# Four changes between the routed experts and the heads of a two-layer vision tower

## What was changed

There are four parts. The outputs of the last two expert steps, not only the last one, are added to the sums by products with a 0/1 matrix, the table is read after ten scatters, and its near and far half are added on VectorE before they are turned. The third norm is done image by image, between these products and the query products. The last rows of the first image move from the loop over heads into the second image's query and key products; those of the second image are spread over more heads. The values of each head stand beside 16 columns of ones, so that the output product gives the row sums, and the exponentials have no `accum_out`.

```diff
         hnm = sb("hnm", [P, 4, 2])
-        hsum = sb("hsum", [P, NB, NG, 2, HPQ])
         hinv = sb("hinv", [P, NB, NG, 2, HPQ])
...
+        values = [over("values0", [P, 3, NH, PAIR], wb_at + 8256),
+                  v[:, :, :, :].rearrange("p b t d -> p (b t d)").rearrange("p (t n c) -> p t n c", t=3, n=NH)]
+        assert NB * 3 * D == 3 * NH * PAIR and 8256 + 4 * 3 * NH * PAIR <= 4 * WE
...
             def get_sums():
-                sp.wait_ge(sem("sums_out"), 16 * (NT - 1))
+                sp.wait_ge(sem("xturn_mm"), NT)
+                sp.wait_ge(sem("score_done"), NT)
+                sp.wait_ge(sem("index_done"), NT)
+                sp.wait_ge(sem("sums_out"), 16 * (NT - 2))
                 for b in BS:
+                    f = NROW + b * S
                     sp.dma_start(v[:, b, 0:2, :], sums_dram[b * S:b * S + 2 * P, :].rearrange("(t p) d -> p t d", p=P))\
                         .then_inc(sem("sums_in", b), 16)
+                    sp.dma_start(v_far[b][:, :, :], sums_dram[f:f + 2 * P, :].rearrange("(t p) d -> p t d", p=P))\
+                        .then_inc(sem("sums_in", b), 16)
                     sp.dma_start(v[0:1, b, 2, :], sums_dram[b * S + 2 * P:(b + 1) * S, :])\
-                        .then_inc(sem("sums_in", b), 16)
-                    sp.wait_ge(sem("hturn_mm"), 2 * NT)
-                    f = NROW + b * S
-                    sp.dma_start(v_far[:, b, :, :], sums_dram[f:f + 2 * P, :].rearrange("(t p) d -> p t d", p=P))\
                         .then_inc(sem("sums_in", b), 16)
                     sp.dma_start(row_far[:, b, :], sums_dram[f + 2 * P:f + S, :]).then_inc(sem("sums_in", b), 16)
 
...
-                if t < NT - 1:
+                if t < NT - 2:
...
+            pool.wait_ge(sem("ln_y", 0), 3)
...
-            norms(3)
+            norm(3, 0, (0, N))
+            norm2(3, 0, (0, N))
+            norm(3, 1, (0, N))
             act.wait_ge(sem("const"), CONST)
+            def last_exp(b):
+                act.wait_ge(sem("last_nm"), b + 1)
+                act.activation(plast[:, b, 0:S], last_scored(b, S), ACT.Exp, bias=lstat[:, b, 1:2],
+                               scale=-1.0, accum_out=lstat[:, b, 2:3]).then_inc(sem("last_exp"), 1)
+
...
+                    if b == 0 and m == 2:
+                        norm2(3, 1, (0, N))
...
-            def last_exp():
-                for b in BS:
-                    act.wait_ge(sem("last_nm"), b + 1)
-                    act.activation(plast[:, b, 0:S], last_scored(b, S), ACT.Exp, bias=lstat[:, b, 1:2],
-                                   scale=-1.0, accum_out=lstat[:, b, 2:3]).then_inc(sem("last_exp"), 1)
+                    if b == 1 and m == 4:
+                        last_exp(0)
...
                     act.activation(ph[:, g % 3, a:z], scm[:, g % 3, a:z], ACT.Exp, bias=hnm[:, g % 3, t:t + 1],
-                                   scale=-1.0, accum_out=hsum[:, b, n // HPQ, t, n % HPQ:n % HPQ + 1]).then_inc(sem("hs_exp"), 1)
+                                   scale=-1.0).then_inc(sem("hs_exp"), 1)
...
-            dve.wait_ge(sem("tile_const"), 6)
-            dve.tensor_scalar(chosen_at, token_id, count[:, NT - 1:NT], None, ALU.is_equal)\
-                .then_inc(sem("chosen_done"), 1)
-            tile_out(NT - 1)
+                elif t + 3 == NT:
+                    dve.wait_ge(sem("tile_const"), 6)
+                    dve.wait_ge(sem("index_done"), NT)
+                    for i in range(2):
+                        link(dve.tensor_scalar(chosen_at[i], token_id, count[:, NT - 2 + i:NT - 1 + i], None,
+                                               ALU.is_equal))
+                    dve.nop().then_inc(sem("chosen_done"), 1)
+            for b in BS:
+                dve.wait_ge(sem("sums_in", b), 64)
+                dve.tensor_tensor(v[0:1, b, 2, :], v[0:1, b, 2, :], row_far[:, b, :], ALU.add)\
+                    .then_inc(sem("row_sb"), 1)
+                dve.tensor_tensor(v[:, b, 0:2, :], v[:, b, 0:2, :], v_far[b][:, :, :], ALU.add)\
+                    .then_inc(sem("row_sb"), 1)
+                if b == 0:
+                    tile_out(NT - 1)
...
                     dve.wait_ge(sem("sums_mm"), KT * b + m + 1)
-                    dve.tensor_tensor(h[:, b, m, 0:S], h[:, b, m, 0:S], bk(b, m)[:, 0:S], ALU.add)\
+                    dve.tensor_tensor(h[:, b, m, 0:S], h[:, b, m, 0:S], sums_bank(b, m)[:, 0:S], ALU.add)\
                         .then_inc(sem("h_done", b), 1)
-            for b in BS:
                 dve.wait_ge(sem("h_done", b), 3 * KT)
-            norms(3)
+                if b == 0:
+                    norm_dev(3, 0, h, (0, N))
+            norm_out(3, 0, (0, N))
+            norm_dev(3, 1, h, (0, N))
+
+            def last_max(b):
...
+            def last_out(b):
+                dve.wait_ge(sem("last_mm"), 3 * b + 3)
+
+                link(dve.tensor_tensor(olm[:, b], last_valued(b).rearrange("p (n c) -> p n c", c=HD),
+                                       ident[0:NH, 0:NH].unsqueeze(2).to_broadcast([NH, NH, HD]), ALU.mult))
+                link(dve.tensor_reduce(ol[:, b, :], olm[:, b].rearrange("p n c -> p c n"), AX, ALU.add))
+                dve.wait_ge(sem("last_exp"), b + 1)
+                link(dve.reciprocal(lstat[:, b, 3:4], lstat[:, b, 2:3]))
+                dve.tensor_scalar(ols[:, b, :], ol[:, b, :], lstat[:, b, 3:4], None, ALU.mult)\
+                    .then_inc(sem("ols_done"), 1)
...
+                    if b == 0 and m == 2:
+                        norm_out(3, 1, (0, N))
+                    if b == 1 and m == 4:
+                        last_max(0)
+                    elif b == 1 and m == 6:
+                        last_turned(0)
...
+                if b == 1:
+                    last_out(0)
+                link(dve.memset(values[b][:, :, :, HD:PAIR], 1.0))
                 for t, (_s0, rows) in enumerate(POS):
                     dve.wait_ge(sem("v1_mm", b), t + 1)
-                    dve.tensor_copy(v[0:rows, b, t, :], bk(b, t)[0:rows, 0:D]).then_inc(sem("v1_sb", b), 1)
+                    dve.tensor_copy(values[b][0:rows, t, :, 0:HD],
+                                    bk(b, t)[0:rows, 0:D].rearrange("p (n c) -> p n c", c=HD))\
+                        .then_inc(sem("v1_sb", b), 1)
 
...
-                link(dve.reciprocal(hinv[:, b, gb], hsum[:, b, gb]))
                 dve.wait_ge(sem("fold_mm"), gr + 1)
-                inv = hinv[:, b, gb].rearrange("p t (u v) -> p (t u) v", v=2).unsqueeze(3)
-                dve.tensor_tensor(osb[:, b, gb].rearrange("p t (u v) c -> p (t u) v c", v=2),
-                                  bank[7][:, 0:2 * P].rearrange("p (a w c) -> p a w c", w=4, c=HD)[:, :, 0:4:3, :],
-                                  inv.to_broadcast([P, HPQ, 2, HD]), ALU.mult).then_inc(sem("osb_done", b), 1)
+                folded = bank[7][:, 0:2 * P].rearrange("p (a w c) -> p a w c", w=2, c=HD)
+                inv = hinv[:, b, gb].rearrange("p t n -> p (t n)").unsqueeze(2)
+                link(dve.reciprocal(inv, folded[:, :, 1, 0:1]))
+                dve.tensor_tensor(osb[:, b, gb].rearrange("p t n c -> p (t n) c"), folded[:, :, 0, :],
+                                  inv.to_broadcast([P, 2 * HPQ, HD]), ALU.mult).then_inc(sem("osb_done", b), 1)
...
+            def add_chosen(t, b, first):
+                pe.wait_ge(sem("outs_sb"), t + 1)
+                for m in range(KT):
+                    last = mm(sums_bank(b, m)[:, 0:N], outs[:, t % 2, m * P:(m + 1) * P], chosen_at[t - NT + 2][:, b, :],
+                              first, not first, skip_group_check=True)
+                    if not first:
+                        last.then_inc(sem("sums_mm"), 1)
+
+            pe.wait_ge(sem("chosen_done"), 1)
+            pe.wait_ge(sem("index_done"), NT)
+            for b in BS:
+                add_chosen(NT - 2, b, True)
             down_tile(NT - 1, e_before)
-            keep_warm(7, 8)
-            pe.wait_ge(sem("chosen_done"), 1)
-            pe.wait_ge(sem("outs_sb"), NT)
-            for b in BS:
-                for m in range(KT):
-                    mm(bk(b, m)[:, 0:N], outs[:, (NT - 1) % 2, m * P:(m + 1) * P], chosen_at[:, b, :], True, False,
-                       skip_group_check=True)
-
-            for b in BS:
-                pe.wait_ge(sem("sums_in", b), 64)
+            def turn_sums(b):
+                pe.wait_ge(sem("row_sb"), 1 + 2 * (b + 1))
                 for m in range(KT):
                     for t, (s0, rows) in enumerate(POS):
-                        cols = slice(m * P, (m + 1) * P)
-                        low = v_far[:, b, t, cols] if t < 2 else row_far[:, b, cols]
-                        mm(bk(b, m)[:, s0:s0 + rows], v[0:rows, b, t, cols], ident[0:rows, 0:rows], False, False,
-                           skip_group_check=True)
-                        last = mm(bk(b, m)[:, s0:s0 + rows], low, ident[0:rows, 0:rows], False, t == len(POS) - 1,
```

(127 more changed lines are left out.)

## The program it belongs to

```python
h = h + _L0_attn_ref(_layernorm(h), ...)
h = h + _L0_ffn_ref(_layernorm(h), gate_w, w1, w2, w3)   # top 2 of 8 experts
...
h = h + _L1_attn_ref(_layernorm(h), W_qkv, W_out)        # x (2, 257, 256), 16 heads of 16
...
    attn = jnp.einsum('bnqh,bnkh->bnqk', q, k) * scale
    mask = -1e10 * (1.0 - jnp.tril(jnp.ones((S, S))))
    attn = softmax(attn + mask)
    out = jnp.einsum('bnqk,bnkh->bnqh', attn, v)
    out = out.reshape(B, -1, S)
    return jnp.einsum('bds,nhd->bsd', out, W_out)
...
h = h + _L1_ffn_ref(_layernorm(h), ...)
```

## Baseline

| what | value |
|---|---|
| time, median of 3 | 345.79 us (344.24 to 349.69) |
| the profiled execution | 343.78 us, its span 342.0 us |
| TensorE busy | 314.3 us (92%) |
| VectorE busy | 165.1 us (48%) |
| ScalarE busy | 124.7 us (36%) |
| GpSimd busy | 65.1 us (19%) |
| mean granted clock | 0.985 |

### Profiler output for the unedited kernel

How to read it: one execution, slowest core, us unless ns; L and a number is a source line. 1 busy time by engine, 2 the same in 40 slices (tenths; PEclk the granted TensorE clock), 3 DMA queues, 4 the chain that set the end, 5 groups by cost and what they waited for, 6 DMA issues and landing times.

```text
span 342.0 us, 5981 instructions
## 1 busy us (share of the span) xinstructions
PE 314.3 (92%) x2065; PEld 213.1 (62%) x2065; DVE 165.1 (48%) x591; ACT 124.7 (36%) x353; POOL 65.1 (19%) x88
## 2 busy tenths in 40 slices
PE   8889999879999979999999799997899978899994
PEld 7576567653444434444444588773566657899993
DVE  3524413664333324433322135454688848577763
ACT  1653334302221212122221215336499934633332
POOL 4300000031222332222211792590000000000000
PEclk9999999999999989999999999998799999999999
DMA  7999999318521831271298405200011130330001
GB/s 231 378 369 362 372 363 357 101 31 277 103 33 31 240 80 12 47 260 31 33 298 215 128 15 154 77 2 0 0 26 30 27 41 8 126 115 12 3 29 33
DMA packets 44985, 43.20 MB, mean 126 GB/s; under 512 B 16208, under 2 KB 37916, under 8 KB 44700
## 3 DMA queue, kind: packets, MB, share of 16 engines
q1 hardware_dynamic: 42556, 39.56, 37.0%
q0 software_dynamic: 2160, 3.07, 5.3%
q10 hardware_dynamic: 240, 0.20, 0.2%
HBM read 38.30 MB, written 4.50 MB: 125 GB/s over the span
## 4 chain that ended last, share of the span: by engine, by line
PE 69%; DVE 10%; DMA 7%; ACT 7%; issue 5%; SPq 1%; DVEq 0%; POOLq 0%; ACTq 0%
PE bank L1241 63%; DMA sums_dram<-outs,index_out 3%; DMA wb<-in_L_ffn_w_dram 3%; ACT probT L748 2%; DVE scm L1135 1%; PE bank L1484 1%; PE bank L1448 1%; DMA rows_in<-rows_dram,index 1%; PE bank L1676 1%; DMA row_far<-sums_dram 1%; DVE dev L832 1%; DVE sg L1142 1%; DVE hid L1196 1%; PE bank L1343 1%; DVE hnm L1135 1%
## 5 line engine op out<-in xcount | busy, mean ns | idle before, releaser
L1241 PE MATMUL bank<-wres,xT 128*64 x240 | 61.0, 569 | 2.7 <-DMA wb<-in_L_ffn_w_dram 2.5
L1241 PEld LDWEIGHTS bank<-wres,xT 128*64 128x64 f32 x240 | 19.8, 138 | 37.5 <-issue 36.4
L1241 PE MATMUL bank<-wres,hT 128*64 x240 | 33.7, 383 | 0.7 <-ACT hT L711 0.7
L748 ACT ACTIVATE probT<-scm,hnm 128x128 f32<-128x128 f32 x64 | 28.4, 445 | 13.4 <-DVE hnm L1135 13.4
L533 POOL DMA_INDIRECT sums_dram<-outs,index_out x11 | 17.5, 1587 | 74.3 <-DVE outs L1041 74.3
L1241 PEld LDWEIGHTS bank<-wres,hT 128*64 128x64 f32 x240 | 19.5, 137 | 11.6 <-issue 3.0
L525 POOL DMA_INDIRECT rows_in<-rows_dram,index x12 | 12.0, 1002 | 72.7 <-DVE index L1006 69.5
L1023 DVE SCALAR_TENSOR_TENSOR hs<-bank,score,gate 128x512 f32<-128x512 f32 x12 | 9.0, 751 | 33.0 <-ACT gate L701 24.4
L1135 DVE CUSTOM_DVE_ANT_0 scm<-bank,causal 128x128 f32<-128x128 f32 x64 | 20.0, 350 | 8.3 <-PE bank L1241 8.3
L1241 PE MATMUL bank<-zero 128*128 128x258 f32 x138 | 22.7, 314 | 1.3 <-DVEq L817 1.3
L1241 PE MATMUL bank<-xhi,whi 128*128 128x258 f32 x80 | 23.1, 289 | 0.8 <-DVE xlo L1183 0.8
(11 more groups left out here) (270 smaller groups left out, 650.3 us busy)
## 6 DMA issues: line engine op xcount, KB each, us to landing
wres<-in_L_ffn_w_dram SPq DMA_DIRECT2D x16, 704.0 KB, 10.2
wb<-in_L_ffn_w_dram SPq DMA_DIRECT2D x8, 704.0 KB, 5.5
wres<-in_L_ffn_w_dram SPq DMA_DIRECT2D x8, 640.0 KB, 10.9
wb<-in_L_ffn_w_dram SPq DMA_DIRECT2D x4, 640.0 KB, 7.6
big<-route_dram SPq DMA_DIRECT2D x2, 1032.0 KB, 5.5
sums_dram<-zero SPq DMA_DIRECT2D x1, 1280.0 KB
raw<-in_L_ffn_Wg_dram SPq DMA_DIRECT2D x8, 128.0 KB, 2.5
raw<-in_L_ffn_Wu_dram SPq DMA_DIRECT2D x8, 128.0 KB, 2.7
```

The costliest lines, as they stand in the source:

```text
L748: act.activation(ph[:, g % 3, a:z], scm[:, g % 3, a:z], ACT.Exp, bias=hnm[:, g % 3, t:t + 1], scale=-1.0, accum_out=hsum[:, b, n // HPQ, t ...
L1241: return pe.matmul(o, w, m, start=start, stop=stop, **kw)
```

## Expected

TensorE, with almost no gaps, was taken to bound the kernel. Sums plus queries and keys came to near 0, the heads' start won 7 us, later heads 2: 345.8 - 9 = 336.8; predicted 336.5 us, range 331.5 to 341.5.

## Measured

The kernel now needs 2.8% less time.

The changed kernel takes 335.72 us in the median (332.78 to 340.21), against 345.01 us of the kernel before: the ratio is 0.9724, with a 95% interval of 0.9653 to 0.9796. In a later session it was 0.9664 (0.9584 to 0.9744). Some executions of most kernels here ran at a visibly lower mean granted clock and are left out of the ratios.

The account below looks back on a forecast made before the run.

Parts of the forecast that it names:

- The sums and the third norm: Up to the first query product: without the scatter, reads run under the last tile's products; first query product 4.6 us earlier.
- Queries and keys: Query and key products, TensorE already fully busy: moved-in work adds 3.4 us, VectorE's last_out and memset about 1 us more.
- The heads' start: First head to second group's copy: last rows half gone, half spread, clock held; about 16 us for 22.8, 7 us won.
- the clock held: At the heads' start: the granted clock, 0.84 before, does not fall; part of the 7 us expected there.
- The later heads: Remaining 20 heads: ScalarE's 0.19 us sum reads go, VectorE binds next at about 1.08 us per head; 2 us won.
- The way to the other side: Rival: clock still falls at heads' start, moved work costs 4.4 us and more, VectorE keeps the old pace; near 347 us.

## Looking back

### Why the prediction was right, and where its terms were off

The forecast was 336.5 us, within 331.5 to 341.5, and 335.72 us were measured. The forecast difference was -9 us, from the 345.8 us known then; the medians differ by -9.3 and the two profiled executions by -7.0.

**The main cause.** The change takes waits and work away from TensorE, the engine that sets the time: of the 7.0 us between the profiled executions 3.8 are its busy time and 3.2 its idle time. They are won in two places: in the sums and the third norm, where the stage is 4.9 us shorter, and at the start of the heads, where it is 4.1 us shorter. The heads that follow give 1.2 us, and the work moved into the queries and keys costs 4.2 us. Three of the parts were undone one by one. With the last rows of both images put back together at the heads' start, and six filler products with them taken out, the kernel ran at 0.9959 of the time before (0.9917 to 1.0001), where the whole change gave 0.9664 (0.9584 to 0.9744) in the same session. With the eleventh expert step scatter-added again it ran at 0.9897 (0.9813 to 0.9981). With the row sums read out behind each exponential again (`accum_out`) it ran at 0.9827 (0.9707 to 0.9946) in another session. The intervals overlap their neighbours', so which part is worth most is not settled.

The losses add up to more than the gain, and in the profiled execution of each variant the granted clock fell: to 0.50 and 0.55 over 14 us of heads with the rows together, to 0.70 and 0.61 over 14.6 us of sums and norm with the scatter, to 0.52 and 0.55 over 14.6 us of heads with `accum_out`. A variant's loss is therefore not what its part had won; in the kernel before, the sums ran at the full clock. Nor does all of a loss belong to the edit: of the 7.4 us by which the profiled execution with the rows together was longer than the changed kernel's, 4.1 us lie in the stages that were touched and 3.0 us in code ahead of them that was the same. Not tried alone are the third norm image by image, the additions on VectorE and the filler products.

**The sums and the third norm, forecast -4.6 us.** From the last expert tile's turning to the first query product it was 15.89 us instead of 20.78, -4.9. The step, that the reads of the sums table leave the chain and TensorE runs through, is right. What was not seen is how close it is to a fall of the clock: with one more scatter ahead of the reads and the rest kept, the stage took 24.16 us, longer than in the kernel before.

**Queries and keys, forecast +4.4 us.** 24.77 instead of 20.57 us, +4.2: the stage had no gap of TensorE to hide the moved work in. With the last rows taken out of it again it was 21.36 us.

**The heads' start, forecast -7 us.** From the first masked minimum to the copy of the second group of heads. This term was mis-sized: the profile gave -4.1 (18.70 instead of 22.78 us, where 16 were forecast). The forecast counted on the last-row work being halved and spread and on "the clock held"; the second is the step that failed. The change makes GpSimd's splitting of expert weights wait for the third norm; in the trace it starts at 201.50 us and no longer at 194.02, and ends at 239.2 and no longer at 231.0, so that it runs beside the last-row work on VectorE. A 16x16 multiplication there took 1.73 us for 0.22, TensorE waited 2.47 us, and the clock was 0.71 for the 5.8 us after. With only that multiplication moved to ScalarE the stage took 15.69 us at the full clock, which is the forecast's 16, though a like clash in the stage ahead cost that execution 1.0 us. In another execution the unaltered changed kernel lost its time to the same clash one instruction earlier, 1.36 us for 0.20. That the later start of GpSimd is what brings them together is read from the two traces; a kernel without that wait was not run.

**The later heads, forecast -2 us.** It was -1.2 us: four heads took 4.48 us, not the forecast 4.3, against 4.73 before. The mechanism, that ScalarE's reads of the row sums set the pace, is right: with `accum_out` put back four heads took 4.73 to 4.75 us again. The size was off because it was counted from VectorE's work alone; without the reads VectorE (16.29 of 17.90 us busy) and TensorE (16.87) are both near full.

The sum came out better than its terms, and that is luck. In the profiled executions the four terms add up to -6.0 us where they were forecast at -9.2, and 0.97 us more come from code that wasn't changed; the other 2.3 us up to the medians' -9.3 lie within the spread of executions: of those that the ratio uses, the changed kernel's are 4.0 us apart (332.78 to 336.77) and the kernel before's 2.4 us (343.43 to 345.79).

**The way to the other side.** The prediction named as its strongest rival that the clock still falls at the heads' start while the moved work costs its 4.4 us, near 347 us. The clock did fall there, to 0.71 over 5.8 us, but for a shorter time than before. The kernel with the last rows together shows what a longer fall does: its heads' start took 23.00 us.

### What to carry to other kernels

Price a wait of TensorE by what follows it as well as by its length: here waits of 1.30 to 2.47 us were followed by 6 to 15 us at a lower clock, though one of 1.17 us in the kernel before and one of 1.39 us in a variant were not, and undoing either of two parts took back more than half of what all of them had won. When a helper engine's bulk work is postponed, look at what it will then run beside, and read a small VectorE instruction that takes a microsecond against the end of the GpSimd instruction next to it. Work that moved into a stage without gaps cost 4.2 us where 4.4 had been counted; it paid because the place that it left had waits and a low clock.

### What the runs showed that was not expected

Small VectorE instructions with operands in SBUF took five to eight times their length when they met a GpSimd subtraction, and ended 0.02 to 0.09 us after it: 16x16 `tensor_scalar` 1.73 and 1.20 for 0.22 us, 128x64 `tensor_tensor` 1.36, 1.45 and 1.37 for 0.20 us. The reciprocal of 16x1 ahead of the multiplication took 0.15 us each time, beside a running GpSimd subtraction too.

A wait of 1.30 us of TensorE was followed by a clock of 0.71 in one execution, one of 1.39 us by the full clock in another, at the same place of nearly the same kernel; what decides between the two these runs don't show.
